# Two-layer cross-attention and experts: register reads in batches of six, one weight transfer per slot, transposes reordered, and one tile ahead of attention 1

## The diff under test

- Register numbers are read up to six at a time (`RUN`), without the runtime check of their bounds, on SyncE and on TensorE.
- The gate/up and down weights of an expert stand in one DRAM array `w0` (rows of 1216 values, 128 rows an expert) and one buffer row, so a slot has one transfer in place of two; for every slot but the first it is conditional, as before.
- TensorE transposes the next slot's x ahead of gate/up, no longer behind it, and ScalarE copies it ahead of silu.
- Tile 0 alone is prepared ahead of attention 1. Its fold runs on VectorE, its read-back is alone in flight, and tile 1 follows within the first units. The low parts of M's groups 2 and 3 move ahead in VectorE's order.

```diff
+WROW = CH * PAIR + 2 * DIM
-SKIP = ({}, {})
+RUN = 6
...
-        gu_w, dn_w = w.take(WB, CH * PAIR), w.take(WB, 2 * DIM)
+        w_slot = w.take(WB, WROW)
+        gu_w, dn_w = w_slot[:, :, 0:CH * PAIR], w_slot[:, :, CH * PAIR:WROW]
...
-            return n // NG if L and n % NG == 0 and 2 <= n // NG < TILES else None
+            return n // NG if L and n % NG == 0 and 1 <= n // NG < TILES and t >= 0 else None
...
                 fill_x(0)
-                ln2_high(1)
                 qk_high(L, 1)
...
                 gains(L)
+                m_low(L, 2)
+                fold(0, eng=nc.vector)
                 combine(0)
                 ln2_stats(0)
                 ln2_aggr(0)
-                m_low(L, 2)
                 ln2_norm(0)
+                m_low(L, 3)
+                ln2_low(0)
+                q_low(L, 1)
                 combine(1)
-                ln2_low(0)
                 ln2_stats(1)
-                ln2_aggr(1)
-                m_low(L, 3)
-                ln2_norm(1)
-                q_low(L, 1)
-                ln2_low(1)
...
                 k_low(L, 0)
-                fold(0)
                 ln2_rstd(0)
                 fold(1)
-                ln2_rstd(1)
                 fold(2)
...
+        def held(engine, row, first, count, top):
+
+            return nc.values_load_multi_w_load_instructions(
+                e_row[0:1, row, first:first + count], engines=[engine], min_val=0, max_val=top,
+                skip_runtime_bounds_check_because="counts of experts, clamped or reduced modulo the buffers on the chip")[1]
...
             def gate_up(s_):
-                eng.wait_ge(w_in[s_ % WB], 32 * (s_ // WB + 1))
+                eng.wait_ge(w_in[s_ % WB], 16 * (s_ // WB + 1))
                 eng.wait_ge(S["xT"], s_ + 1)
                 wait(eng, S["mul"], s_ - 1)
-                if s_ == 1:
-                    eng.wait_ge(S["e_row"], 5)
-                at[s_ % 2] = bass.ds(eng.value_load(e_row[0:1, 2, s_:s_ + 1], min_val=0, max_val=WB - 1), 1) if s_ else slice(0, 1)
...
-            at = [None, None]
+            at = [slice(0, 1)]
+
+            def buffers(first, count):
+                if first == 1:
+                    eng.wait_ge(S["e_row"], 5)
+                at.extend(bass.ds(v_, 1) for v_ in held(mybir.EngineType.PE, 2, first, count, WB - 1))
             turn_x(0)
             for s_ in range(SLOTS + 1):
                 if s_:
                     turn_h(s_ - 1)
+                if s_ + 1 < SLOTS:
+                    turn_x(s_ + 1)
                 if s_ < SLOTS:
                     gate_up(s_)
-                if s_ + 1 < SLOTS:
-                    turn_x(s_ + 1)
                 if s_:
                     down(s_ - 1)
+                if s_ % RUN == 0 and s_ + 1 < SLOTS:
+                    buffers(s_ + 1, min(RUN, SLOTS - s_ - 1))
...
             for s_ in range(SLOTS + 1):
+                if s_ + 1 < SLOTS:
+                    take_x(s_ + 1)
                 if s_ < SLOTS:
                     silu(s_)
-                if s_ + 1 < SLOTS:
-                    take_x(s_ + 1)
...
             for s_ in range(SLOTS):
-                e_ = sp.value_load(e_row[0:1, 0, s_:s_ + 1], min_val=0, max_val=E0 - 1)
-                if s_ == 1:
-                    sp.wait_ge(M0s["e_row"], 5)
+                if s_ % RUN == 0:
+                    if s_:
+                        sp.wait_ge(M0s["e_row"], 5)
+                    count = min(RUN, SLOTS - s_)
+                    e_ = held(mybir.EngineType.SP, 0, s_, count, E0 - 1)
+                    if s_ == 0:
+                        sp.dma_start(w_slot[:, 0:1, :], d["w0"][bass.ds(e_[0], 1)].rearrange("e p n -> p e n")).then_inc(w_in[0], 16)
+                        sp.wait_ge(M0s["e_row"], 5)
+                    new = held(mybir.EngineType.SP, 1, s_, count, 1)
+                    at = held(mybir.EngineType.SP, 2, s_, count, WB - 1)
                 if s_:
-                    new = sp.value_load(e_row[0:1, 1, s_:s_ + 1], min_val=0, max_val=1)
-                    at = sp.value_load(e_row[0:1, 2, s_:s_ + 1], min_val=0, max_val=WB - 1)
-                    cond, spot = new > 0, bass.ds(at, 1)
-                else:
-                    cond, spot = None, slice(0, 1)
-                wait(sp, M0s["y_done"], s_ - WB + 1)
-                sp.dma_start(gu_w[:, spot, :], d["gu"][bass.ds(e_, 1)].rearrange("e p n -> p e n"), cond=cond,
-                             **SKIP[bool(s_)]).then_inc(w_in[s_ % WB], 16)
-                sp.dma_start(dn_w[0:HALFM, spot, :].rearrange("p a (c n) -> p (a c) n", c=2),
-                             d["wd"][bass.ds(e_, 1)].rearrange("e (c p) n -> p (e c) n", c=2), cond=cond,
-                             **SKIP[bool(s_)]).then_inc(w_in[s_ % WB], 16)
+                    wait(sp, M0s["y_done"], s_ - WB + 1)
+                    sp.dma_start(w_slot[:, bass.ds(at[s_ % RUN], 1), :], d["w0"][bass.ds(e_[s_ % RUN], 1)].rearrange("e p n -> p e n"),
+                                 cond=new[s_ % RUN] > 0).then_inc(w_in[s_ % WB], 16)
...
             for t in range(TILES):
                 wait(sp, L2["add"], t - 1)
+                if t == 1:
+                    sp.wait_ge(got_in[0], 16)
                 sp.dma_start(got[t % 2], yt_d[0:TOP0 * TOK, :].rearrange("(k t p) n -> t p k n", t=TILES, p=P)[t]).then_inc(
...
             ln2_turn(0)
-            ln2_turn(1)
```

More of the change, by code:

```diff
@@ L929, in scatter_y, with fold @@
                                    bounds_check=TOP0 * TOK - 1, oob_is_err=False).then_inc(y_out[s_ % YBUF], 16)
-        def fold(t):
-            eng, half = nc.gpsimd, TOP0 // 2
+        def fold(t, eng=nc.gpsimd):
+            half = TOP0 // 2
             eng.wait_ge(got_in[t % 2], 16 * (t // 2 + 1))
@@ L969, in two_ps @@
         def two_ps(t):
-            return ps[:, (0, 5)[t] if t < 2 else 1, 0:DIM].rearrange("p (c n) -> p c n", c=CH)
+            return ps[:, 0 if t == 0 else 1, 0:DIM].rearrange("p (c n) -> p c n", c=CH)
         def ln2_turn(t):
@@ L1058, in gate_up @@
             def gate_up(s_):
-                eng.wait_ge(w_in[s_ % WB], 32 * (s_ // WB + 1))
+                eng.wait_ge(w_in[s_ % WB], 16 * (s_ // WB + 1))
                 eng.wait_ge(S["xT"], s_ + 1)
                 wait(eng, S["mul"], s_ - 1)
-                if s_ == 1:
-                    eng.wait_ge(S["e_row"], 5)
-                at[s_ % 2] = bass.ds(eng.value_load(e_row[0:1, 2, s_:s_ + 1], min_val=0, max_val=WB - 1), 1) if s_ else slice(0, 1)
                 for ch in range(CH):
-                    wide = gu_w[:, at[s_ % 2], ch * PAIR:(ch + 1) * PAIR].rearrange("p a n -> p (a n)")
+                    wide = gu_w[:, at[s_], ch * PAIR:(ch + 1) * PAIR].rearrange("p a n -> p (a n)")
                     last = nc.tensor.matmul(ps[:, G0B[s_ % 2], 0:PAIR], xT_f[s_ % 2][:, ch, :], wide,
@@ L1082, in down @@
                 for c_ in range(2):
-                    wide = dn_w[0:HALFM, at[s_ % 2], c_ * DIM:(c_ + 1) * DIM].rearrange("p a n -> p (a n)")
+                    wide = dn_w[0:HALFM, at[s_], c_ * DIM:(c_ + 1) * DIM].rearrange("p a n -> p (a n)")
                     last = nc.tensor.matmul(ps[:, Y0B[s_ % 2], 0:DIM], hT_f[s_ % 2][0:HALFM, c_, :], wide,
@@ L1224, in m0_gate_dve @@
             eng.wait_ge(S["e_row"], 3)
+            nc.vector.memset(e_row[:, 1, 0:1], 0.0)
             nc.vector.tensor_tensor(e_row[:, 1, 1:SLOTS2], runs[:, 1:SLOTS2], j_row[0:1, 0, 0:SLOTS2 - 1], ALU.subtract)
@@ L1787 @@
     a["gvec"] = np.stack([w[f"L{L}_xattn_{g}"] for L in range(2) for g in ("gq", "gk")], axis=1)
-    a["gu"] = np.concatenate([w["L0_ffn_w_gate"], w["L0_ffn_w_up"]], axis=2).reshape(E0, CH, P, PAIR).transpose(
+    w0 = np.zeros((E0, P, WROW), np.float32)
+    w0[:, :, 0:CH * PAIR] = np.concatenate([w["L0_ffn_w_gate"], w["L0_ffn_w_up"]], axis=2).reshape(E0, CH, P, PAIR).transpose(
         0, 2, 1, 3).reshape(E0, P, CH * PAIR)
-    a["wd"] = w["L0_ffn_w_down"]
+    w0[:, 0:HALFM, CH * PAIR:] = w["L0_ffn_w_down"].reshape(E0, 2, HALFM, DIM).transpose(0, 2, 1, 3).reshape(E0, HALFM, 2 * DIM)
+    a["w0"] = w0
     a["g0"], a["g1"] = w["L0_ffn_gate_weight"].T, w["L1_ffn_Wr"]
```

## The program it belongs to

```python
x = x + xattn0(layernorm(x), ctx)    # x: 8 x 128 x 256; 16 heads of 128
x = x + ffn0(layernorm(x))           # 28 experts of width 176, the top 6 of each token
x = x + xattn1(layernorm(x), ctx)
x = x + ffn1(layernorm(x))           # 7 experts, the top 2, and a shared one

def ffn0(x):                         # 1024 tokens, FP32
    scores = softmax(x @ gate_weight.T)
    w, idx = top_k(scores, 6); w = w / (w.sum(-1) + 1e-20)
    return sum(w[:, e] * (silu(x @ w_gate[e]) * (x @ w_up[e])) @ w_down[e] for e in experts)
```

## Where the time went without the edit

| what | before |
|---|---|
| time, median of 3 runs | 970.64 us |
| the profiled execution | 972.63 us |
| its span in the trace | 970.9 us |
| granted TensorE clock, mean | 0.947 of full speed |
| PE busy / DVE / ACT / POOL | 837.6 / 601.8 / 572.5 / 543.6 us |
| gate/up of the 75 slots of layer 0, first to last start | 299.1 to 554.1 us |

### One profiled run, no edit

One profiled execution on the slowest core, in us unless ns is written; L12 is line 12 of the kernel. 1 busy time (PEld: TensorE's weight loads), 2 busy tenths in 40 slices (PEclk: granted clock), 3 DMA queues, 4 the chain that ended last, 5 costly groups with the idle time before them and its releaser, 6 DMA issues.

```text
span 970.9 us, 17536 instructions
## 1 busy us (share of the span) xinstructions
PE 837.6 (86%) x4830; PEld 694.7 (72%) x4830; DVE 601.8 (62%) x1331; ACT 572.5 (59%) x1462; POOL 543.6 (56%) x579
## 2 busy tenths in 40 slices
PE   4799999999556888878878847999999997999997
PEld 3689999998443555555556536888888986788886
DVE  6877877776383333333323366788888764767765
ACT  4898888887152333333323338888888872655552
POOL 4866666665005655656546457767676656355530
PEclk9999999999757999999989969999999998999998
DMA  9220000000012444455540040111001000111101
GB/s 313 80 87 7 7 6 8 1 7 6 11 45 85 138 129 130 155 154 163 172 162 9 2 130 32 35 33 34 1 2 66 1 1 34 33 40 60 32 0 43
DMA packets 38919, 59.58 MB, mean 61 GB/s; under 512 B 7717, under 2 KB 28203, under 8 KB 38831
## 3 DMA queue, kind: packets, MB, share of 16 engines
q1 hardware_dynamic: 31631, 45.23, 14.6%
q0 software_dynamic: 7200, 13.31, 4.4%
HBM read 78.79 MB, written 12.04 MB: 94 GB/s over the span
## 4 chain that ended last, share of the span: by engine, by line
PE 63%; DVE 12%; issue 9%; POOL 7%; ACT 5%; DMA 3%; SPq 1%; DVEq 0%; POOLq 0%; ACTq 0%
PE ps L244 11%; PE ps L246 11%; PE ps L245 11%; PE ps L1067 10%; PE ps L1084 7%; PE ps L513 4%; POOL small_sb L784 3%; PE ps L563 2%; PE ps L1075 2%; PE ps L527 2%; PE ps L1054 2%; PE ps L522 1%; ACT F_sb L618 1%; DVE small_sb L699 1%; DVE small_sb L697 1%
## 5 line engine op out<-in xcount | busy, mean ns | idle before, releaser
L244 PE MATMUL ps<-R_sb 128*128 128x256 f32 (+1 forms) x808 | 289.2, 358 | 21.2 <-DVE R_sb L724 5.0
L246 PE MATMUL ps<-R_sb 128*128 128x256 f32 (+1 forms) x808 | 276.2, 342 | 0.0
L245 PE MATMUL ps<-R_sb 128*128 128x256 f32 (+1 forms) x808 | 276.2, 342 | 0.0
L244 PEld LDWEIGHTS ps<-R_sb 128*128 128x128 f32 x808 | 157.9, 195 | 38.1 <-issue 11.5
L246 PEld LDWEIGHTS ps<-R_sb 128*128 128x128 f32 x808 | 157.5, 195 | 17.1
L245 PEld LDWEIGHTS ps<-R_sb 128*128 128x128 f32 x808 | 158.3, 196 | 11.0
L784 POOL TENSOR_TENSOR small_sb<-small_sb 128x8 f32<-128x8 f32 x64 | 105.3, 1645 | 77.2 <-DVE small_sb L701 76.9
L1067 PE MATMUL ps<-F_sb 128*128 (+1 forms) x300 | 114.7, 507 | 33.7 <-issue 28.3
L917 POOL DMA_INDIRECT F_sb<-xs,x_row_sb x75 | 77.0, 1026 | 100.8 <-PE ps L1054 36.5
L618 ACT ACTIVATE F_sb<-ps,small_sb 128x128 f32<-128x128 f32 x256 | 114.5, 466 | 31.6 <-POOL small_sb L778 30.4
L1067 PEld LDWEIGHTS ps<-F_sb 128*128 128x128 f32 x300 | 53.6, 199 | 69.3 <-issue 54.5
(11 more groups left out here) (216 smaller groups left out, 1662.8 us busy)
## 6 DMA issues: line engine op xcount, KB each, us to landing
F_sb<-gu SPq DMA_DIRECT2D x75, 352.0 KB
F_sb<-wd SPq DMA_DIRECT2D x75, 176.0 KB
F_sb<-w SPq DMA_DIRECT2D x8, 770.0 KB, 4.3
F_sb<-yt SPq DMA_DIRECT2D x8, 768.0 KB, 4.6
F_sb<-wo SPq DMA_DIRECT2D x4, 1024.0 KB, 9.0
F_sb<-wvT SPq DMA_DIRECT2D x4, 512.0 KB, 6.9
F_sb<-wq SPq DMA_DIRECT2D x4, 512.0 KB, 8.1
F_sb<-wq SPq DMA_DIRECT2D x2, 1024.0 KB, 7.8
```

The costliest lines, as they stand in the source:

```text
L244: nc.tensor.matmul(out, lH, rH, start=start, stop=False, skip_group_check=True)
L245: nc.tensor.matmul(out, lH, rL, start=False, stop=False, skip_group_check=True)
L246: return nc.tensor.matmul(out, lL, rH, start=False, stop=stop, skip_group_check=True)
```

## Timing with the edit

Faster: a run takes 3.2% less time than it did.

The kernel after takes 939.09 us (median of 4 runs, 936.83 to 947.95), the kernel before 970.99 us beside it (4 runs, 969.86 to 971.66). The ratio is 0.9678 with a 95% interval of 0.9615 to 0.9741, so 32 us are gone. The profiled execution is the longest of the runs after: 947.95 us, with a span of 945.4 us.

What follows compares the result with a forecast made beforehand. The prediction took GpSimd's gather and scatter issues (2.93 us) to bound the slots. It summed 970.6 - 15 (slots) - 4 (SyncE stalls) - 3 (hand-over) = 948.6, say 949 us; range 935 to 961.

Steps and rivals of the forecast that it cites:

- the register read on TensorE in front of gate/up: Layer 0's expert slots: TensorE idles 28.3 us with no other engine to wait for, where it reads its buffer number.
- the bound: Expert slots: GpSimd's gather and scatter issues, 2.93 us scatter to scatter, limit how short a slot can get.
- the term: 75 expert slots: an undisturbed slot falls from about 3.15 us to 2.95 to 3.0, 75 x 0.2 = 15 us.
- The cap of 28 us: TensorE in front of gate/up: up to 28 us of idle time could go, before GpSimd's bound.
- The order of the x transposes: TensorE in the slots: x transposes go where the gap in front of gate/up was; no size of its own.
- SyncE: Expert slots: with one transfer and fewer reads a slot on SyncE, 4 us of stalls go.
- The hand-over: From the expert slots to attention 1: tile 0 no longer held by tile 1; net about 3 us saved.
- The fold: Hand-over: tile 0's fold, 1.80 us on GpSimd, gets about 0.8 us shorter on VectorE.
- tile 1's work enters the first units: Attention 1's first units: a cost set against the hand-over's gain, within its net of about 3 us.

## Afterwards

### Why the prediction was right in its direction and its range, and low in its size

The forecast was 949 us, 21.6 below 970.6; measured were 939.1 us, 31.9 below 971.0.

**The main cause is as it was named: the register read on TensorE in front of gate/up.** The forecast took the idle time there, 28.3 us that no engine explains, for the read of the buffer number, and expected the reads behind down to hide in part behind the wait for the multiplication. With one checked read a slot put back in front of gate/up and all else changed, the kernel took 980.1 us against 939.1. With one checked read a slot behind down it took 941.9 us. So moving the checked read gives some 38 us in the changed kernel. That reads are made six at a time gives nothing that could be seen: one at a time, unchecked, behind down took 937.6 us. The check of bounds, which the forecast didn't speak of, was half of the cost in front of gate/up: without it the read there left the kernel at 957.6 us, 22 us less than with it, and only 18 to 20 us remained for the place. Behind down the check costs 3 to 4 us at most. No run moved the read alone in the kernel before, so these sums hold beside the other parts of the change.

**The step that failed is the bound: "GpSimd bounds it ... 2.93 us", from which the slot was to fall from 3.15 to 2.95 or 3.0 and the term was sized at 15 us.** The forecast held that GpSimd's gathers and scatters let no slot be shorter than that. The median slot fell to 2.61 us. The 2.93 us between two scatters of the kernel before was read as GpSimd's own pace because both gaps in it, 0.50 us in front of the gather and 0.39 in front of the scatter, are marked "issue":

```profile
497.29 1.02 POOL L917 DMA_INDIRECT F_sb<-xs,x_row_sb  x1 [0.50 <-issue]
```

With the x transposes put back behind gate/up in the changed kernel the gaps are 0.30 and 0.31 us, and scatters follow each other every 2.65 us. So 0.3 us of the 2.93 was no floor, and what filled it the profile doesn't name. The page of the kernel before also had a row against the bound: GpSimd's gathers waited 36.5 us for TensorE's transposes of x (L1054), in 35 of the 75 slots, so there it was TensorE that held GpSimd.

```profile
L917 POOL DMA_INDIRECT F_sb<-xs,x_row_sb x75 | 77.0, 1026 | 100.8 <-PE ps L1054 36.5
```

**The cap of 28 us was wrong too.** The forecast let no more go than TensorE's idle time in front of gate/up, and that undercounts the read. One slot of the kernel before:

```profile
480.26 0.38 PE L1075 MATMUL ps<-ident_sb,F_sb 128*88 128x128 f32 x2
...
481.08 1.45 PE L1067 MATMUL ps<-F_sb 128*128 x4 [0.44 <-issue]
```

From the transposes of h to gate/up are 0.82 us here (0.73 in the median slot), of which 0.44 are shown as idle. With the reads behind down and the old order of the x transposes it takes 423.34 - 423.12 = 0.22 us. The difference is 0.5 to 0.6 us a slot, and 74 slots with 0.51 us each make 38 us. In the Trainium skill, "DMA: Bandwidth & Descriptors", section "Latency and other measured facts", gives a floor of about 600 ns for a `tensor_load`. The traces here show less: the TENSOR_LOAD of one number on TensorE lasts 0.30 us, and unchecked in front of gate/up it lengthened the slot by 2.97 - 2.61 = 0.36 us. The measurement decides; the difference of 0.5 to 0.6 us holds the check as well.

**The order of the x transposes was taken for part of the gain and is a cost.** The forecast said that the change "puts the x transposes where the gap was". With them put back behind gate/up the kernel took 932.1 us against 939.1 (5 us by the ratios, whose intervals overlap) and the slot 2.49 us against 2.61. Ahead of gate/up they lengthen the chain from the transposes of h to gate/up (0.48 against 0.22 us), and TensorE then waits 0.32 us for the multiplication with only down beside it.

**SyncE was under-sized.** Forecast were 4 us for one transfer and fewer reads on SyncE. With its three checked reads and two transfers a slot put back the kernel took 950.8 us, 11.7 more, and gate/up waited for weights 16.5 us in 16 places, not 10.0 us in 5. The faster slots made its share larger: with 2.6 us a slot where its transfers are skipped and 3.4 us where they are made, it can catch up beside slots of 3.18 us and not beside 2.61. Whether the reads or the second transfer cost more wasn't tried.

**The hand-over gave nothing clear of noise where 3 us were forecast.** Tile 0 alone is prepared ahead of attention 1, and tile 1 within its first units. The first unit of attention 1 came 3.9 us sooner after the last scatter (15.34 against 19.25 us). The fold is shorter by 0.84 us on VectorE (0.96 against 1.80), as forecast. But tile 1's preparation then held unit 1, which started 7.21 us after unit 0 and not 4.71. With the hand-over undone the kernel took 939.2 us against 939.1, and from the last scatter to the end of the span its trace has 411.7 us, where kernels with the new hand-over have 409.0 to 412.8. The forecast had "tile 1's work enters the first units" as a counter-term and took it too low: three units later 0.4 us of the lead was left.

**Some was given back to transfers.** 75 slots, each 3.18 - 2.61 = 0.57 us shorter, would be 43 us; the median shows 32. With the weight transfers left out the kernel took 925.8 us, so waiting for weights, the lower clock behind such waits and what else the transfers disturb still cost it 13 us. In the profiled execution TensorE waited 10.0 us for weights (4.8 before) and 6.8 us for gathered x.

**That the measured time fell into the range of 935 to 961 us is in part luck.** The gain in the slots was sized far too low, and 939.1 us is only 4 us above the lower end. The 11 us between 43 and 32, and the 5 to 7 us that the new order of the x transposes costs, were no terms of the forecast; without either the time would by these numbers have been below 935 us.

### What to carry to other kernels

Before an engine's gap is taken as its floor, look for the same pair of instructions where the engine is behind all others; time marked "issue" in a kernel that is bound elsewhere can hold more than the engine needs (2.93 against 2.65 us here). A register read on the engine that carries the chain belongs where that engine would wait anyway; its place and its check of bounds mattered here, the number read at once did not. When a gap in the chain closes, nothing else is to be moved into the chain with it: work that is ready early serves as cover behind the chain's last step.

### What the runs showed of the hardware that was not expected

A register read on TensorE is a TENSOR_LOAD of 0.30 us (median of 74), and with the check of bounds 0.15 and 0.02 us of two more instructions. In front of gate/up, the unchecked read lengthened the slot from 2.61 to 2.97 us and the checked one to 3.29 us, so the check adds 0.32 us, more than its two instructions last. A batch of six takes 1.47 us in one instruction. Behind 1 us of matmuls and a wait all of these disappear: 2.61 us a slot with one checked read, one unchecked, or a batch every six slots.

The executions of the kernel after spread over 11 us (936.8 to 947.9), those of before over 1.8 us beside it and over up to 7.2 us in the other sets (966.7 to 973.8 in one of them). In its longest one, the profiled, the clock granted over the slots (300 to 530 us) was 0.93, and with the x transposes put back (300 to 512 us) it was 0.99. The windows of the kernel after, then of the other (stretch, its length, busy us and count of PE, PEld, DVE, ACT and POOL, granted clock, DMA share, GB/s):

```profile
300.00:530.00 230.00, 208.13 (x883) 142.12 (x882) 87.35 (x303) 91.59 (x230) 147.05 (x145) 0.93 0.44 145
```

```profile
300.00:512.00 212.00, 191.49 (x885) 136.60 (x884) 87.63 (x302) 84.67 (x230) 147.67 (x144) 0.99 0.48 157
```

About the same number of matmuls is 16.6 us busier in the first. But this execution is not the usual one: with reads one at a time behind down, and with the hand-over undone, slots of the same 2.61 us had a clock of 0.97 (300 to 517 and 300 to 520 us). From the first gather to the last scatter those two took 226.6 and 230.1 us, against 239.8 in the profiled execution of the kernel after and 222.4 with the x transposes put back. Why the clock falls more often in the longest one, and how much of the 7 us between the two kernels is that, stays open: only one execution of each was traced.
